# Sixteen VectorE columns in a tile's last group, logarithms turned earlier, the early masks in two halves

### What is the reference?

```python
decay = exp(-alpha * age) * maskf
mean_hist = (items * maskf[..., None]).sum(1) / (maskf.sum(1, keepdims=True) + 1e-06)
q = mean_hist @ Wq.T
k, v = items @ Wk.T, items @ Wv.T
scores = einsum('bd,btd->bt', q, k) * scale + log(decay + 1e-12)
attn = softmax(where(mask, scores, -inf))
long_term = einsum('bt,btd->bd', attn, v)
cnt = max(mask.sum(1), 1)
lastk = (ar >= cnt[:, None] - 5) & (ar < cnt[:, None])      # a window of five rows
short_term = (items * lastk[..., None]).sum(1) / denom
g = sigmoid([mean_pop, mean_rec] @ gate_w.T + gate_b)       # means over the same window
user = g * short_term + (1 - g) * long_term
out = layer_norm(user) * ln_gamma + ln_beta
```

### What was edited?

In every fourth group (the last of a tile) VectorE takes 16 columns of each chunk instead of 14, and GpSimd and ScalarE take 9 instead of 11; the four columns more stand behind the attention weights in VectorE's step. The counts and their reciprocals move from SBUF to PSUM. The early masks are loaded and compared in two halves, the second of them behind the first group's rows. The masked logarithms are finished in two parts; TensorE turns the first two sets between the two halves of the first group's masked sums, and their copies stand earlier on VectorE and ScalarE, as do later ones on VectorE. In the step behind the last group, VectorE does the layer-norm operations of the tile before after the softmax of the last group and no longer ahead of it.

```diff
...
 SV = [14, 14]
+SV_LAST = [16, 16]
...
...
     GROUPS_PER_TILE = P // GROUP
     SP_ = [J - n for n in SV]
-    SCORED = sum(SV) // UNUSED_BLOCK
+
+    def vector_columns(g):
+        return SV_LAST if g.const % GROUPS_PER_TILE == GROUPS_PER_TILE - 1 else SV
+
+    def scored_before(g):
+        last_groups = g.const // GROUPS_PER_TILE
+        return ((g.const - last_groups) * sum(SV) + last_groups * sum(SV_LAST)) // UNUSED_BLOCK
+
     SCALE = 1.0 / float(D) ** 0.5
...
...
         mask_all, masked_all = [attn_w[:, n, :].bitcast(U8)[:, 0:USERS_PER_CHUNK * T] for n in range(2)]
         logs_all = x[X_SLOTS - 1][:, 0, :, :].rearrange("p j d -> p (j d)")
-        cnt_q = sb("cnt_q", [P, 3, USERS_PER_CHUNK])
-        cnt, cnt_eps, inv_eps = [cnt_q[:, n, :] for n in range(3)]
         scales = sb("scales", [P, GROUPS])
...
...
         least, half = vector_ps[:, 151:152], vector_ps[:, 152:153]
         logs_v = vector_ps[:, 160:160 + 2 * CHUNKS * J].rearrange("p (c j) -> p c j", j=J)
+        cnt, cnt_eps, inv_eps = [vector_ps[:, 448 + USERS_PER_CHUNK * n:448 + USERS_PER_CHUNK * (n + 1)] for n in range(3)]
         first_times = vector_ps[:, 264:264 + WINDOW]
...
...
         mask_loaded = sem("mask_loaded")
         mask_first_loaded = sem("mask_first_loaded")
+        mask_second_loaded = sem("mask_second_loaded")
         age_loaded = sem("age_loaded")
...
...
             sp.dma_start(mask_all, mask_q).then_inc(mask_loaded, 16)
-            sp.dma_start(mask_first[:, :, :], mask_first_t).then_inc(mask_first_loaded, 16)
+            sp.dma_start(mask_first[:, 0:CHUNKS * 2, :], mask_first_t[:, 0:CHUNKS * 2, :]).then_inc(mask_first_loaded, 16)
             sp.dma_start(logs_all, age_q).then_inc(age_loaded, 16)
-            run_steps(load_rows, 0, GROUPS - 1)
+            load_rows(Step(0))
+            sp.dma_start(mask_first[:, CHUNKS * 2:, :], mask_first_t[:, CHUNKS * 2:, :]).then_inc(mask_second_loaded, 16)
+            run_steps(load_rows, 1, GROUPS - 1)
...
...
                 if g.due(CHUNKS, c + 1 - 2):
                     pool.wait_ge(scored_a, g.times(CHUNKS, c + 1 - 2))
-                nc.gpsimd.tensor_tensor(products[c][:, :, :], x[g.const % X_SLOTS][:, c, SV[c]:J, :],
-                                        query_sb[g.const % 2][:, c:c + 1, :].to_broadcast([P, SP_[c], D]), ALU.mult)\
+                first = vector_columns(g)[c]
+                nc.gpsimd.tensor_tensor(products[c][:, 0:J - first, :], x[g.const % X_SLOTS][:, c, first:J, :],
+                                        query_sb[g.const % 2][:, c:c + 1, :].to_broadcast([P, J - first, D]), ALU.mult)\
                     .then_inc(products_ready, 1)
...
             def build_mask_weights(g):
-                pool.wait_ge(marks_ready, g.const // GROUPS_PER_TILE + 1)
+                pool.wait_ge(marks_ready, g.const // GROUPS_PER_TILE + (1 if g.const < 2 else 2))
                 first = CHUNKS * (g.const % GROUPS_PER_TILE)
...
...
                 if first == 0:
                     act.wait_ge(products_ready, g.times(CHUNKS, c + 1))
-                for j in range(first, end):
+                start = vector_columns(g)[c]
+                for j in range(first, min(end, J - start)):
                     ins = nc.scalar.activation(products[c][:, j, :], products[c][:, j, :], ACT.Copy,
-                                               accum_out=raw[g.const % 2][:, c, SV[c] + j:SV[c] + j + 1])
-                if end == SP_[c]:
+                                               accum_out=raw[g.const % 2][:, c, start + j:start + j + 1])
+                if first < J - start <= end:
                     ins.then_inc(scored_a, 1)
...
...
                 if ahead:
                     copy_query(i + 1)
+
+                rest = J - vector_columns(i)[0] - 2
                 if load:
-                    sum_products(i, 0, 6, 9)
+                    sum_products(i, 0, 6, rest)
                 if behind:
...
...
                         exp_gate(n)
                 if load:
-                    sum_products(i, 0, 9, SP_[0])
+                    sum_products(i, 0, rest, SP_[0])
             log_decay()
+            copy_turned_logs(1)
             copy_sums(Step(0))
             copy_mean(Step(0))
             copy_query(Step(0))
-            copy_turned_logs(1)
             sum_products(Step(0), 0, 0, 4)
...
...
                 pe.wait_ge(mean_copied, g.times(1, 1))
                 if g.due(1, -1):
-                    pe.wait_ge(scored_v, g.times(SCORED, -SCORED))
+                    pe.wait_ge(scored_v, scored_before(g - 1))
                 for c in range(CHUNKS):
...
...
                 if n == 0:
                     pe.wait_ge(logs_summed, 1)
+                if n == 2:
+                    pe.wait_ge(logs_summed, 2)
                 if n >= 2 and n % 2 == 0:
...
...
             prepare()
             masked_sums(Step(0), 0)
+            turn_logs(0)
+            turn_logs(1)
             masked_sums(Step(0), 1)
             turn_sums(Step(0))
             queries(Step(0))
-            for n in range(4):
-                turn_logs(n)
+            turn_logs(2)
+            turn_logs(3)
             run_steps(step, 0, GROUPS + 5)
...
...
             dve.wait_ge(consts_cast, 7)
+            def mark_first(first, end):
+                nc.vector.tensor_tensor(marks[:, CHUNKS * first:CHUNKS * end, :], mask_first[:, CHUNKS * first:CHUNKS * end, :],
+                                        half.rearrange("p (c j) -> p c j", c=1)
+                                        .to_broadcast([P, CHUNKS * (end - first), J]), ALU.is_gt).then_inc(marks_ready, 1)
+
             def mark_rows(k):
-                if k.const == 0:
-                    first, values, bound = 0, mask_first[:, :, :], half
-                else:
-                    first, bound = CHUNKS, least
-                    at = CHUNKS * GROUPS_PER_TILE * k.const
-                    values = logs_p[:, at + first:at + CHUNKS * GROUPS_PER_TILE, :]
-
-                    last = GROUPS_PER_TILE * k.const - 1
-                    dve.wait_ge(mask_w_ready, last + 1 - vector_masks(last + 1))
-                nc.vector.tensor_tensor(marks[:, first:, :], values,
-                                        bound.rearrange("p (c j) -> p c j", c=1)
-                                        .to_broadcast([P, CHUNKS * GROUPS_PER_TILE - first, J]),
+                at = CHUNKS * GROUPS_PER_TILE * k.const
+
+                last = GROUPS_PER_TILE * k.const - 1
+                dve.wait_ge(mask_w_ready, last + 1 - vector_masks(last + 1))
+                nc.vector.tensor_tensor(marks[:, CHUNKS:, :], logs_p[:, at + CHUNKS:at + CHUNKS * GROUPS_PER_TILE, :],
+                                        least.rearrange("p (c j) -> p c j", c=1)
+                                        .to_broadcast([P, CHUNKS * (GROUPS_PER_TILE - 1), J]),
                                         ALU.is_gt).then_inc(marks_ready, 1)
...
...
                     dve.wait_ge(query_copied, g.times(1, 1))
-                block, at = divmod(g.times(sum(SV), sum(SV[:c]) + j), UNUSED_BLOCK)
+                block, at = divmod(UNUSED_BLOCK * scored_before(g) + sum(vector_columns(g)[:c]) + j, UNUSED_BLOCK)
                 if at == 0 and block >= UNUSED_BLOCKS:
...
...
             def add_logs(g):
                 dve.wait_ge(scored_a, g.times(CHUNKS, CHUNKS))
-                dve.wait_ge(scored_v, g.times(SCORED, SCORED))
+                dve.wait_ge(scored_v, scored_before(g + 1))
                 dve.wait_ge(logs_copied, g.per(2).times(1, 1))
...
...
                 nc.vector.tensor_copy(qk[:, :], sums_ps[:, 0:D]).then_inc(weights_ready, 1)
                 nc.vector.tensor_copy(wv_t[:, :], turn_ps[:, 0:D]).then_inc(weights_ready, 1)
-
-            def mark_first():
-                dve.wait_ge(mask_first_loaded, 16)
-                dve.wait_ge(consts_cast, 9)
-                mark_rows(Step(0))
...
...
                     ALU.mult).then_inc(users_ready, 1)
-            def mark_logs():
+            def mark_logs(first, end):
                 dve.wait_ge(masked_ready, 1)
                 dve.wait_ge(log_ready, 1)
-                nc.vector.scalar_tensor_tensor(out=logs_all, in0=masked_all, scalar=MASKED, in1=logs_all,
+                logs = logs_all.rearrange("q (m j) -> q m j", j=J)[:, :, first:end]
+                nc.vector.scalar_tensor_tensor(out=logs, in0=masked_all.rearrange("q (m j) -> q m j", j=J)[:, :, first:end],
+                                               scalar=MASKED, in1=logs,
                                                op0=ALU.mult, op1=ALU.add).then_inc(logs_summed, 1)
...
...
                 def upto(n):
                     nonlocal at
-                    for column in range(at, min(n, sum(SV))) if load else ():
-                        score(i, int(column >= SV[0]), column - SV[0] * (column >= SV[0]))
-                    at = n
+                    columns = vector_columns(i)
```

(30 more changed lines are left out.)

### What does the profiler show before the change?

One profiled execution on the slowest core, in us unless ns is written; L12 is line 12 of the kernel. 1 busy time (PEld: TensorE's weight loads), 2 busy tenths in 40 slices (PEclk: granted clock), 3 DMA queues, 4 the chain that ended last, 5 costly groups with the idle time before them and its releaser, 6 DMA issues.

```text
span 610.7 us, 24785 instructions
## 1 busy us (share of the span) xinstructions
PE 530.6 (87%) x7744; PEld 344.0 (56%) x7744; DVE 569.2 (93%) x4547; ACT 528.6 (87%) x3164; POOL 535.8 (88%) x247
## 2 busy tenths in 40 slices
PE   0678898998989889898989998898998988999956
PEld 0445565665656555565656565565666555566634
DVE  6688899998999999899998999999999999999994
ACT  3388889988999998899989899889989988999993
POOL 5689899998899989899997999899999997989970
PEclk9988899998999999899999999899999998999998
DMA  8999999999999999899998999899999998999300
GB/s 285 405 413 409 401 408 407 381 399 351 398 372 395 414 376 390 335 400 374 400 408 337 404 379 374 333 412 404 371 403 378 398 385 339 405 384 405 148 25 9
DMA packets 42034, 220.07 MB, mean 360 GB/s; under 512 B 5168, under 2 KB 7856, under 8 KB 41776
## 3 DMA queue, kind: packets, MB, share of 16 engines
q1 hardware_dynamic: 36144, 211.80, 87.7%
q0 software_dynamic: 2304, 5.33, 2.3%
q10 hardware_dynamic: 3456, 1.38, 0.9%
HBM read 217.44 MB, written 1.05 MB: 358 GB/s over the span
## 4 chain that ended last, share of the span: by engine, by line
POOL 44%; PE 17%; ACT 17%; issue 11%; DVE 9%; DMA 1%; POOLq 0%; ACTq 0%; DVEq 0%
POOL products L376 31%; ACT products L487 12%; PE attn_ps L625 7%; POOL mask_w L387 6%; DVE unused_v L836 4%; PE query_ps L666 3%; PE sums_ps L625 3%; POOL age_win L402 3%; POOL window L414 2%; PE turn_ps L655 2%; POOL pop_win L402 2%; ACT attended L506 2%; PE turn_ps L721 1%; ACT sums_sb L521 1%; DMA alpha<-n_L_rec_decay_alpha_dram 1%
## 5 line engine op out<-in xcount | busy, mean ns | idle before, releaser
L376 POOL TENSOR_TENSOR products<-x,query_sb 128x1408 f32<-128x1408 f32 x128 | 409.1, 3207 | 38.6 <-ACT products L487 35.2
L487 ACT ACTIVATE products<-products 128x128 f32<-128x128 f32 x1408 | 413.9, 298 | 29.0 <-POOL products L376 28.8
L836 DVE CUSTOM_DVE_ANT_0 unused_v<-x,query_ps 128x128 bf16<-128x128 f32 x1792 | 416.8, 283 | 3.8 <-ACT query_sb L536 3.8
L487 ACT ACTIVATION_READ_ACCUMULATOR products<-products 128x1 f32 x1408 | 268.2, 190 | 0.0
L625 PE MATMUL attn_ps<-x,attn_w 128*32 128x256 f32 (+1 forms) x3328 | 231.0, 386 | 14.1 <-DVE attn_w L892 13.0
L625 PE MATMUL sums_ps<-x,mask_w 128*32 128x256 f32 (+1 forms) x3328 | 198.5, 378 | 1.9 <-issue 1.1
L625 PEld LDWEIGHTS sums_ps<-x,mask_w 128*32 128x32 f32 (+1 forms) x3328 | 124.3, 110 | 61.9 <-issue 5.5
L836 DVE DVE_READ_ACCUMULATOR2_ANT raw<- 128x1 f32 x1792 | 153.4, 86 | 0.0
L625 PEld LDWEIGHTS attn_ps<-x,attn_w 128*32 128x32 f32 (+1 forms) x3328 | 103.2, 110 | 80.9 <-DVE attn_w L892 22.0
L387 POOL TENSOR_TENSOR mask_w<-marks,own 128x800 f32<-128x800 f32 x49 | 76.2, 1555 | 5.2 <-DVE marks L812 4.9
L655 PE MATMUL turn_ps<-pick,sums_sb 128*128 128x32 f32 x256 | 40.4, 281 | 40.4 <-ACT sums_sb L521 39.9
(11 more groups left out here) (118 smaller groups left out, 344.9 us busy)
## 6 DMA issues: line engine op xcount, KB each, us to landing
x<-in_r_hist_items_dram SPq DMA_DIRECT2D x64, 1664.0 KB, 8.0
x<-in_r_hist_items_dram SPq DMA_DIRECT2D x64, 1536.0 KB, 11.8
x<-in_r_hist_age_hours_dram SPq DMA_DIRECT2D x1, 1600.0 KB, 9.8
out_dram<-result ACTq DMA_DIRECT2D x16, 64.0 KB, 4.4
attn_w<-in_r_hist_mask_dram SPq DMA_DIRECT2D x1, 400.0 KB, 5.3
pop_win<-n_r_hist_popularity_dram,row_idx POOLq DMA_INDIRECT x16, 5.7
age_win<-in_r_hist_age_hours_dram,row_idx POOLq DMA_INDIRECT x16, 5.7
window<-in_r_hist_items_dram,row_idx POOLq DMA_INDIRECT x16, 7.4
```

What stands on the lines that cost most here:

```text
L376: nc.gpsimd.tensor_tensor(products[c][:, :, :], x[g.const % X_SLOTS][:, c, SV[c]:J, :], query_sb[g.const % 2][:, c:c + 1, :].to_broadcast( ...
L487: ins = nc.scalar.activation(products[c][:, j, :], products[c][:, j, :], ACT.Copy, accum_out=raw[g.const % 2][:, c, SV[c] + j:SV[c] + j + 1])
L836: ins = nc.vector.tensor_tensor_reduce(unused_v[:, UNUSED_BLOCK * (block % UNUSED_BLOCKS) + at, :], x[g.const % X_SLOTS][:, c, j, :], quer ...
```

### What were the times without the change?

| | before |
|---|---|
| time, median of 3 runs (lowest to highest) | 611.55 us (609.97 to 611.83) |
| profiled execution, its own time / its span | 612.65 us / 610.7 us |
| busy: VectorE (DVE) | 569.2 us, 93% |
| busy: GpSimd (POOL) | 535.8 us, 88% |
| busy: TensorE (PE) | 530.6 us, 87% |
| busy: ScalarE (ACT) | 528.6 us, 87% |
| read from HBM | 217.44 MB, 358 GB/s over the span |
| the last pieces of rows are issued at | 559.92 us |
| granted TensorE clock, mean | 0.973 |

### What was expected?

The prediction took the kernel as balanced over four engines, with VectorE closest to its limit in the steady part. From 611.5 us it took off 2.0, 1.2 and 1.0 us, giving 607.3 us, in 8 of 10 cases 602.5 to 611.5 us.

### Did it help?

Run time went down by 0.94%.

The changed kernel takes 606.02 us (605.38 to 606.81), the kernel before 611.37 us (609.97 to 611.83) in its now four runs; the ratio is 0.9906 with a 95% interval of 0.9879 to 0.9933. The profiled execution took 606.14 us, its span is 604.2 us against 610.7 us before.

The account below looks back on a forecast made before the run.

Parts of the forecast that it names:

- That VectorE's idle time pays for its further columns: Steady part: four more columns per tile cost VectorE 14.9 us over 16 tiles, paid from 22.4 us of idle time.
- The steady part's 2.0 us: Steady part: at most 7.5 us come back, 2.0 us taken because part of the idle time is outside these groups.
- The tail's 1.2 us: Tail: shorter products and four ScalarE columns fewer bring the last chain, up to the softmax, forward by about 1.2 us.
- The start's 1.0 us: Start: counts in PSUM save time, turned logarithms add about 1.1 us of TensorE work before the first query; 1.0 us net.
- The rival: Waits come from work order; 14.9 us added displace some 10 us idle; about 616 us; slower by over 0.3%: 0.12.

### Why was the prediction right in its sum and wrong in two of its terms?

Main cause: the kernel got faster because VectorE, which sets the pace, lost its waits for ScalarE's column sums: 18.5 us before, 3.8 us after, and none behind the third group. The four further columns in a tile's last group did it. With them alone the kernel took 607.24 us where the kernel before took 611.91 us, a ratio of 0.9917, against 0.9906 of the whole change.

The prediction said 607.3 us (602.5 to 611.5) as a sum of three gains, 2.0 us in the steady part, 1.2 us in the tail and 1.0 us at the start, with a chance of 0.68 for faster by over 0.3%. 606.02 us were measured, 5.4 us less than before where 4.2 us were forecast. The mechanism of the first term held, but its size was far off; the tail's term failed; the start's stays open. That the sum came near is luck: the steady part alone brought more than the three terms together.

- **That VectorE's idle time pays for its further columns** held. Between 110 and 530 us its idle time fell from 13.8 to 0.8 us. The prediction placed the waits around the last group of a tile; the trace of before has 21 of its 23 waits in that group or the one behind it. With the sixteen columns in the second group of each tile, the same work in all, a tile took 35.50 us, hardly less than the 35.54 us before, and the kernel 614.65 us. The reason that it gave for that place, GpSimd's fetch of the window rows, was not tested by itself.
- **The steady part's 2.0 us** was mis-sized: 6.9 us came (the attention weights of group 0 start 0.51 us later than before, those of group 62 6.39 us earlier), or 0.45 us a tile. The prediction set a price of 14.9 us for the columns against 22.4 us of idle time and took only 2.0 of the 7.5 us left, "as part of that idle time is outside these groups". Part was outside: 3.8 us are one wait for the first query, and 3.8 us in the first three groups stayed. But waits for ScalarE's exponentials, which the sum left out, went as well, and between groups 0 and 62 the idle time fell by 17.1 us. Against 14.9 us that would leave 2.2 us, close to the 2.0 us taken. The step that failed is the price: VectorE's work in that stretch grew by 10.2 us only. Four columns in a row took 0.84 us, 0.21 us each and not 0.233 us (the second group of a tile went from 8.51 to 9.35 us with them). And a wait costs more than its idle time, since the operation behind it does not overlap the end of the one ahead (columns of 0.28 us start 0.21 us apart where nothing waits): the first group of a tile had 9.18 us of work with a wait and 9.10 us without, and the last group's work grew by 0.75 us and not by 0.84 us.
- **The tail's 1.2 us** failed as a step: the prediction took the last softmax for the path to the end. Before, TensorE was busy with the group before the last until 601.01 us, and the last attention weights were ready at 601.08 us, so an earlier softmax had about 0.1 us to give. After, the last weights start 8.51 us earlier than before and those of the group ahead 6.39 us, and the end of the span comes 6.5 us earlier, 0.1 us more than that group. TensorE's sums of that group took 4.53 us (4.46 us before), part of them at half the granted clock. With the layer norm put back ahead of the last softmax the kernel took 606.66 us, ratio 0.9916. The move, a help by the prediction, costs time where the last softmax ends later than TensorE's sums of the group before: with 14 columns the kernel took 616.05 us with it (ratio 1.0070) and 613.28 us without it on another chip (ratio 0.9989), since TensorE's denominators wait for the first layer-norm operation, and the sums behind them begin at a granted clock of 0.53. With eighteen columns the same wait was 1.76 us.
- **The start's 1.0 us** stays open. The counts in PSUM saved 2.3 us (scales at 14.72 us instead of 17.04 us), more than expected of them, but the turned logarithms, which took 1.98 us and not 1.1 us and waited 0.8 us for VectorE, stand between the halves of the first masked sums, and the first query's copy began at 25.82 us (before 25.64 us). Other executions look better: the same start began it at 23.82 to 25.16 us in the profiles of five other kernels, the old one at 26.37 us in the kernel with the columns alone. Timed alone, the start gave a ratio of 0.9989 (0.9952 to 1.0027), which holds both no gain and the 1.0 us.
- **The rival**, that the waits come from the order of work and the added columns are paid without return, fell for sixteen columns. The next four are paid without return: with eighteen the kernel took 619.34 us, ratio 1.0109, a tile 0.83 us longer than with sixteen and VectorE idle for 0.8 us of 420.

### What carries over to other kernels?

Where the engine that sets the pace has idle time, look up in which group of the cycle its waits stand, and move work to it only there: four columns next to the waits brought 0.45 us a tile, the same four columns elsewhere in the tile next to nothing, and four more cost 0.83 us. The gain is the idle time that goes less the work that comes. Count only waits that the moved work can shorten, and take the price of the work from its pitch in a row (0.21 us a column here) and not from a row's busy time divided by its count (0.233 us). In the tail, look up when the engine behind the one that was relieved comes free: a result that is ready earlier is worth nothing until TensorE is free, and an operation moved out of the way on one engine can be what another waits for.

### What was not expected of the hardware?

- A pause of one to four microseconds in TensorE's work near the end can cost more than itself: the 50 to 52 attention matmuls of one group took 2.89 to 3.00 us at a granted clock of 1.00 and 4.46 to 4.69 us where it fell to 0.50 for part of them. It doesn't always fall: behind pauses of 2.02 us the sums of one group took 4.58 us in the kernel after and 2.89 us in the one with the layer norm first. In the kernel with neither the columns nor the old order of the tail, a wait of 1.38 us became a loss of 3.2 us in the span in this way.
- VectorE's operation on 16 numbers took 1.12 us with its operands in SBUF, up to the end of a GpSimd pass, in two executions, and 0.18 us with them in PSUM, with the same pass going on; the eight behind it went from 2.57 to 1.22 us.
- The first masked sums can run at half their later rate at a granted clock of 1.00 in the records: 24 matmuls took 2.79 us at 16.63 us and 1.50 us at 26.61 us in the kernel after, and 2.79 us in the profiles of all five experiments with the new start. With the old start all 52 took 4.27 and 5.32 us, against 2.89 us for 50 later ones.
